# A quantised feed-forward block: the first scale before the block switch, the second pass by tiles, unread products between the passes, and the rounding of later chunks of x on another engine

## What was changed

The maximum of x, its turn and spread, the first scale with its inverse, the rounding of chunk 0 (now on VectorE) and the scaled weights' factors move to the end of the first block, as does the load of the silu table. In the first pass GpSimd no longer rounds x: ScalarE rounds chunk c + 2 after tile 3 of chunk c, and GpSimd zeroes the padding rows of `hid` chunk by chunk. Between the passes TensorE runs 18, 3 and 6 products that nobody reads. In the second pass chunk 0 is rounded and clamped tile by tile (tile 0 on VectorE, the others rounded on ScalarE) and chunk 1 by halves, and the down products of these chunks go tile by tile; ScalarE's rounding of later chunks comes after a scaling, one chunk further ahead.

The declarations moved to the first block (`top`, `lead`, `row`, `scl`, `inv`, `magic`, `sga`, and the semaphores F) and the constant `HALVES = (0, NI // 2)` are left out here.

```diff
@@ -1132,6 +1144,13 @@
 
                     schedule(pe, head, tick, tail)
 
+                    pe.wait_ge(F["constants"], 2)
+                    pe.wait_ge(S["osum_read"], 2 * NB)
+                    pe.wait_ge(F["top_ready"], 1)
+                    nc.tensor.transpose(osum[0:1, 0, 0:P], top[:, 0:1], ident[:]).then_inc(F["top_turned"], 1)
+                    pe.wait_ge(F["top_found"], 1)
+                    mm(osum[:, 1, 0:1], row[:], lead[:, 0:1]).then_inc(F["top_spread"], 1)
+
                 @block.scalar
                 def _(act):
...
@@ -1449,6 +1468,9 @@
                         copy_x2(B[15], 1)
 
                     schedule(act, head, tick, tail)
+
+                    act.wait_ge(F["constants"], 2)
+                    nc.scalar.activation(first[:], magic[:], ACT.Silu)
 
                 @block.vector
...
@@ -1865,6 +1887,21 @@
 
                     schedule(ve, head, tick, tail, chain, 2 * NK + 3 + NG * 3)
 
+                    ve.wait_ge(S["amax_ready"], NB)
+                    nc.vector.tensor_reduce(top[:, 0:1], amx[:], AX.X, ALU.max).then_inc(F["top_ready"], 1)
+                    ve.wait_ge(F["top_turned"], 1)
+                    nc.vector.tensor_reduce(lead[:, 0:1], osum[0:1, 0, 0:P], AX.X, ALU.max).then_inc(F["top_found"], 1)
+                    ve.wait_ge(F["top_spread"], 1)
+                    nc.vector.tensor_scalar(scl[:, 0:1], osum[:, 1, 0:1], sig[:, 0:1], 1.0 / QMAX, ALU.mult, ALU.mult
+                                            ).then_inc(F["chain"], 1)
+                    ve.wait_ge(F["chain"], 1)
+                    nc.vector.reciprocal(inv[:, 0:1], scl[:, 0:1]).then_inc(F["inverse_ready"], 1)
+                    ve.wait_ge(F["inverse_ready"], 1)
+                    ve.wait_ge(S["x2T_copied"], CH // L)
+                    nc.vector.tensor_scalar(x2t[:, :, 0:CH], x2t[:, :, 0:CH], inv[:, 0:1], MAGIC, ALU.mult, ALU.add
+                                            ).then_inc(F["x_magic"], 1)
+                    nc.vector.tensor_scalar(sga[:], sgu[:], scl[:, 0:1], None, ALU.mult).then_inc(F["scale_ready"], 1)
+
                 @block.gpsimd
                 def _(pool):
                     nc.gpsimd.memset(ident[:], 0.0).then_inc(s_id, 1)
...
@@ -1879,6 +1916,8 @@
                     nc.gpsimd.memset(kst[SROWS:KROWS, :, :, :].rearrange("p a s q -> p (a s q)"), 1.0).then_inc(s_id, 1)
                     pool.wait_ge(s_id, 5)
                     nc.gpsimd.memset(magicp, MAGIC).then_inc(s_id, 1)
+                    nc.gpsimd.memset(magic[:], MAGIC).then_inc(F["constants"], 1)
+                    nc.gpsimd.memset(row[:], 1.0).then_inc(F["constants"], 1)
 
                     def power(dst, src, s):
...
@@ -2178,35 +2207,29 @@
             with nc.Block() as block:
                 @block.gpsimd
                 def _(pool):
-                    nc.gpsimd.memset(magic[:], MAGIC).then_inc(F["constants"], 1)
-                    nc.gpsimd.memset(row[:], 1.0).then_inc(F["constants"], 1)
-                    pool.wait_ge(F["constants"], 2)
-                    nc.gpsimd.memset(hid[ROWS[-1]:P, NI - 1, :], 0.0).then_inc(F["constants"], 1)
-
-                    def magic_of(c):
-                        v = x2t[:, :, cols(c)]
-                        nc.gpsimd.tensor_scalar(v, v, inv[:, 0:1], MAGIC, ALU.mult, ALU.add).then_inc(F["x_magic"], 1)
+                    nc.gpsimd.memset(hid[ROWS[-1]:P, NI - 1, cols(0)], 0.0).then_inc(F["constants"], 1)
 
                     pool.wait_ge(F["constants"], 3)
-                    pool.wait_ge(F["inverse_ready"], 1)
                     for c in range(NC):
-                        if 0 < c < NC - 1:
-                            magic_of(c + 1)
                         for t in range(1, NI, 2):
                             r = ROWS[t]
                             pool.wait_ge(F["ups_ready"], of(c, t))
                             nc.gpsimd.tensor_tensor(hid[0:r, t, cols(c)], ups[0:r, t // 2, :],
                                                     sil[0:r, t % 3, :], ALU.mult).then_inc(F["odd_ready"], 1)
+                            if c < NC - 1 and t == 3:
+                                made(pool, c, 3)
+                                nc.gpsimd.memset(hid[ROWS[-1]:P, NI - 1, cols(c + 1)], 0.0).then_inc(F["constants"], 1)
+                                pool.wait_ge(F["constants"], 4 + c)
 
                 @block.scalar
                 def _(act):
-                    act.wait_ge(F["constants"], 2)
-                    nc.scalar.activation(ups[:, 0, 0:1], magic[:], ACT.Silu)
                     act.wait_ge(F["inverse_ready"], 1)
-                    for c in range(2):
+                    def round_x(c):
                         v = x2t[:, :, cols(c)]
                         nc.scalar.activation(v, v, ACT.Identity, bias=magic[:], scale=inv[:, 0:1]
                                              ).then_inc(F["x_magic"], 1)
+
+                    round_x(1)
                     act.wait_ge(F["scale_ready"], 1)
                     for c in range(NC):
                         for t in range(NI):
@@ -2222,6 +2245,8 @@
                                     made(act, c - 1, t)
                                 nc.scalar.activation(ups[0:r, t // 2, :], gup[0:r, t % 3, 1, :], ACT.Copy,
                                                      scale=sga[0:r, 1, t:t + 1]).then_inc(F["ups_ready"], 1)
+                            if c < NC - 2 and t == 3:
+                                round_x(c + 2)
 
                     def hid_magic(v, s):
                         nc.scalar.activation(v, v, ACT.Identity, bias=magic[:], scale=inv[:, 1:2]).then_inc(s, 1)
@@ -2236,36 +2261,25 @@
                         last.then_inc(F["scaled"], 1)
 
                     act.wait_ge(F["inverse_ready"], 2)
-                    hid_magic(hid[:, 0:NI // 2, cols(0)], F["hid_halved"])
-                    hid_magic(hid[:, NI // 2:NI, cols(0)], F["hid_magic"])
-                    hid_magic(hid[:, :, cols(1)], F["hid_magic"])
+                    for t in range(1, NI):
+                        hid_magic(hid[:, t, cols(0)], F["tile_magic"])
+                    for a in HALVES:
+                        hid_magic(hid[:, a:a + NI // 2, cols(1)], F["tile_magic"])
+                    hid_magic(hid[:, :, cols(2)], F["rest_magic"])
                     act.wait_ge(F["scale_ready"], 2)
                     for c in range(NC):
-                        if c + 2 < NC:
-                            hid_magic(hid[:, :, cols(c + 2)], F["hid_magic"])
                         scale_down(c)
+                        if c + 3 < NC:
+                            hid_magic(hid[:, :, cols(c + 3)], F["rest_magic"])
 
                 @block.vector
                 def _(ve):
-                    done = [0]
+                    done = [1]
 
                     def link(ins):
                         done[0] += 1
                         ins.then_inc(F["chain"], 1)
                         ve.wait_ge(F["chain"], done[0])
-
-                    def scale_of(j):
-
-                        ve.wait_ge(F["top_turned"], j + 1)
-                        nc.vector.tensor_reduce(lead[:, j:j + 1], turned, AX.X, ALU.max).then_inc(F["top_found"], 1)
-                        ve.wait_ge(F["top_spread"], j + 1)
-                        link(nc.vector.tensor_scalar(scl[:, j:j + 1], spread, sig[:, j:j + 1],
-                                                     1.0 / QMAX, ALU.mult, ALU.mult))
-                        nc.vector.reciprocal(inv[:, j:j + 1], scl[:, j:j + 1]).then_inc(F["inverse_ready"], 1)
-
-                    nc.vector.tensor_reduce(top[:, 0:1], amx[:], AX.X, ALU.max).then_inc(F["top_ready"], 1)
-                    scale_of(0)
-                    nc.vector.tensor_scalar(sga[:], sgu[:], scl[:, 0:1], None, ALU.mult).then_inc(F["scale_ready"], 1)
 
                     def quantise(c):
                         ve.wait_ge(F["x_magic"], c + 1)
@@ -2278,8 +2292,8 @@
                     def largest(c, half):
 
                         t = half * NI // 2
-                        if c == 0:
-                            ve.wait_ge(F["constants"], 3)
+                        if half:
+                            ve.wait_ge(F["constants"], 3 + c)
                         made(ve, c, t + NI // 2 - 2)
                         made(ve, c, t + NI // 2 - 1)
                         nc.vector.tensor_reduce(hmx[:, half, c:c + 1], hid[:, t:t + NI // 2, cols(c)], AX.XY, ALU.max,
@@ -2303,23 +2317,45 @@
                     largest(NC - 1, 1)
                     ve.wait_ge(F["hid_max"], 2 * NC)
                     nc.vector.tensor_reduce(top[:, 1:2], hmx[:], AX.XY, ALU.max).then_inc(F["top_ready"], 1)
-                    scale_of(1)
+                    ve.wait_ge(F["top_turned"], 2)
+                    nc.vector.tensor_reduce(lead[:, 1:2], turned, AX.X, ALU.max).then_inc(F["top_found"], 1)
+                    ve.wait_ge(F["top_spread"], 2)
```

(111 more changed lines are left out.)

## The computation

```python
def _L0_ffn_ref(x, clip_x, clip_down, w_gate, w_up, w_down):
    ...
    def _act_fake_quant(x, clip_factor):
        scale = jax.nn.sigmoid(clip_factor) * jnp.max(jnp.abs(x)) / QMAX
        return jnp.clip(_ste_round(x / scale), -QMAX - 1.0, QMAX) * scale

    def _weight_fake_quant(w):
        scale = jnp.max(jnp.abs(w), axis=1, keepdims=True) / QMAX
        return jnp.clip(_ste_round(w / scale), -QMAX - 1.0, QMAX) * scale
    xq = _act_fake_quant(x, clip_x[0])
    gate = jnp.einsum('bsh,ih->bsi', xq, _weight_fake_quant(w_gate))
    up = jnp.einsum('bsh,ih->bsi', xq, _weight_fake_quant(w_up))
    h = _act_fake_quant(jax.nn.silu(gate) * up, clip_down[0])
    return jnp.einsum('bsi,hi->bsh', h, _weight_fake_quant(w_down))
h = _L0_tok_ref(x, ...)
h = h + _L0_attn_ref(_layernorm(h, axis=-1), ...)
h = h + _L0_ffn_ref(_layernorm(h, axis=-1), L0_ffn_clip_x, L0_ffn_clip_down, L0_ffn_w_gate, L0_ffn_w_up, L0_ffn_w_down)
return h
```

## The kernel as it stood

| what | us |
|---|---|
| time, median of 3 runs (lowest, highest) | 683.89 (682.65, 685.26) |
| the profiled execution's own time | 682.8 |
| its span in the profile | 681.0 |
| busy in the span: TensorE / VectorE / GpSimd / ScalarE | 601.2 / 538.4 / 447.5 / 386.5 |
| mixer and attention, to the end of the last copy into x2t | 0 to 566.77 |
| first gate product; end of the last up product | 571.91; 628.83 |
| first down product | 641.13 |

### Profiler output for the unedited kernel

The page is one execution under the profiler, slowest core; times in us unless marked ns, Lnnn a source line. Parts: engine busy times, 40 slices in busy tenths (PEclk is TensorE's granted clock), DMA queues, the critical chain, the costliest instruction groups (busy, mean ns, idle before and its releaser), DMA issues. The chain is left out here.

```text
span 681.0 us, 14226 instructions
## 1 busy us (share of the span) xinstructions
PE 601.2 (88%) x4490; PEld 368.4 (54%) x4490; DVE 538.4 (79%) x987; ACT 386.5 (57%) x729; POOL 447.5 (66%) x539
## 2 busy tenths in 40 slices
PE   5276889999999999999999999999988965888396
PEld 3153646566766666665767666666653632322143
DVE  2877587878879797888888797988876754899685
ACT  1541446555655656555656656565654645788593
POOL 6225377787887878796888878787876773676000
PEclk9669799999999999999999999999999995899599
DMA  8417255453726263444527162534347000000024
GB/s 237 124 37 180 94 94 145 105 147 72 176 61 171 79 139 124 93 149 99 153 64 185 54 162 88 128 124 93 116 72 188 2 1 0 2 0 1 0 93 155
DMA packets 95462, 68.23 MB, mean 100 GB/s; under 512 B 5056, under 2 KB 95168, under 8 KB 95424
## 3 DMA queue, kind: packets, MB, share of 16 engines
q1 hardware_dynamic: 95424, 67.75, 38.2%
HBM read 38.11 MB, written 29.36 MB: 99 GB/s over the span
## 5 line engine op out<-in xcount | busy, mean ns | idle before, releaser
L1529 DVE TENSOR_REDUCE nm<-rg 128x2 f32<-128x512 f32 x256 | 165.1, 684 | 20.2 <-PE rg L490 18.5
L1170 ACT ACTIVATE pr<-ex 128x512 f32<-128x512 f32 x256 | 138.4, 593 | 71.7 <-PE ex L490 69.2
L1926 POOL TENSOR_TENSOR pair<-pr 128x1024 f32<-128x1024 f32 x64 | 151.1, 2361 | 7.6 <-ACT pr L1170 7.5
L490 PE MATMUL rg<-kst,qst 96*128 96x256 bf16 x512 | 92.3, 278 | 8.9 <-DVE nm L1529 6.5
L490 PE MATMUL ex<-qst,kst 98*128 98x256 bf16 x512 | 78.6, 273 | 1.1 <-ACT pr L1170 0.6
L490 PE MATMUL osum<-pr,vs 128*32 128x256 f32 x1024 | 75.3, 388 | 1.6 <-DVE tt L1557 1.6
L490 PEld LDWEIGHTS rg<-kst,qst 96*128 96x128 bf16 x512 | 37.7, 98 | 63.0 <-DVE nm L1529 42.0
L490 PE MATMUL gen<-ewt,ekv 128*128 128x256 f32 x256 | 63.5, 393 | 0.1
L490 PEld LDWEIGHTS ex<-qst,kst 98*128 98x128 bf16 x512 | 45.0, 97 | 24.8 <-issue 11.1
L1569 DVE RECIPROCAL yw<-yw 128x256 f32<-128x256 f32 x32 | 56.1, 1753 | 1.1
L1951 POOL TENSOR_TENSOR spl<-rest,spl 128x512 bf16<-128x512 f32 x32 | 37.1, 1159 | 27.6 <-ACT spl L1233 27.2
(11 more groups left out here) (144 smaller groups left out, 1235.8 us busy)
## 6 DMA issues: line engine op xcount, KB each, us to landing
split_scratch<-spl SPq DMA_DIRECT2D x32, 384.0 KB, 2.9
qst<-split_scratch SPq DMA_DIRECT2D x32, 384.0 KB, 5.5
kst<-split_scratch SPq DMA_DIRECT2D x32, 384.0 KB, 6.9
split_scratch<-spl SPq DMA_DIRECT2D x32, 256.0 KB, 2.8
xts<-in_xt SPq DMA_DIRECT2D x16, 256.0 KB, 2.8
xns<-in_xn SPq DMA_DIRECT2D x16, 256.0 KB, 3.1
split_scratch<-spl SPq DMA_DIRECT2D x32, 128.0 KB, 2.0
out_h<-x2t SPq DMA_DIRECT2D x8, 512.0 KB, 2.9
```

Of the source, the lines that this page charges most:

```text
L490: return nc.tensor.matmul(o, a, b, start=start, stop=stop)
L1170: nc.scalar.activation(pr[:, u % 4, 2 * half:2 * half + 2, :], ex[:, half, :], ACT.Exp, scale=float(FH) ** -0.5).then_inc(S["exp_done"], 1)
L1529: nc.vector.tensor_reduce(nm[:, b[1] % 2, j // 4 % 2, c:c + 2], rg[:, n % 2, :].rearrange("p (s k) -> p s k", s=2), AX.X, ALU.max, negate= ...
L1926: nc.gpsimd.tensor_tensor(ps2[:, m % 2], pr[:, 2 * m % 4], pr[:, 2 * m % 4 + 1], ALU.add).then_inc(S["pair_ready"], 1)
```

## A guess before measuring

Serial small steps bound the first seam, VectorE the first pass, and a 4 us loop of ScalarE's work and two hidden buffers the second's later chunks. 1.6 + 0.3 + 2.7 = 4.6 us saved; forecast 679.5 us, range 676.8 to 683.0.

## On the chip

Change in run time: -0.39%.

The kernel after the change takes 681.16 us (median of 22 runs, 676.83 to 683.50) against 683.70 us before (22 runs): ratio 0.9961, 95% interval 0.9949 to 0.9973. That is 2.5 us less by the medians, 1.8 to 3.5 us by the interval. One of the 22 runs before took 2734.43 us; without it their median is 683.53 us. The profiled execution took 682.53 us and its span is 680.7 us, where the span before is 681.0 us: the two differ by only 0.3 us, so the profiles have to be read stage by stage.

What follows compares the result with a forecast made beforehand.

Steps and rivals of the forecast that it cites:

- The first seam, forecast 1.6 us: Last maximum of x to first gate product: most of block start, GpSimd's large memset and ScalarE's rounding go, 1.6 us saved.
- The first pass, forecast 0.3 us saved: First pass: ScalarE idles about 1.1 us a chunk, so the 1.19 us rounding fits in six chunks; 0.3 us saved.
- the forecast's way to a slower kernel: ScalarE limits first pass, six chunks grow 0.6 to 0.8 us; TensorE idles into low clock among single tiles: 684.5 us; slower 0.07.
- The second pass, forecast 2.7 us kept: Second pass with tiles of 512 instead of 1536 columns: 2.7 us kept at the end, after the unread products' 0.3 us.
- a lead of 5 us: Second pass: first product about 1.3 us after the inverse, chunk 1 done about 644.5 rather than 649.5; lead not kept.
- ScalarE's 4 us a chunk: Second pass, later chunks: ScalarE still rounds 3072 columns and scales for each, about 4 us apiece.
- the two buffers: Second pass: two hidden buffers tie VectorE, TensorE and the finish into a loop of the same 4 us.
- The unread products, forecast as a delay of 0.3 us at the spread: Second seam: the products nobody reads hold up the spread by some 0.3 us, already allowed for in the 2.7 us.

## Afterwards

### Why the direction was right, and where the sizes failed

The forecast was 679.5 us, 4.4 us less (its three terms add up to 4.6); measured were 2.5 us less. The direction was right, and so was the claim that the second pass brings the most, but two of its three terms failed in what they rested on, and that one of these two came near in size was luck.

**Main cause.** The gain is the second pass by tiles and the shorter first seam. The second pass with its unread products alone gave ratio 0.9973 (0.9948 to 0.9997). From the second inverse, the step that makes the second scale usable, to the last sum it takes 40.1 to 40.3 us in three profiles with unread products, 41.4 in a fourth and 39.6 without them, instead of 42.5 to 42.7. The early scale, with the rounding moved to ScalarE, gave 0.9982 (0.9962 to 1.0001) alone, which by the time is not told from no change; its stage shows the gain: the first seam, from the last maximum of x to the end of chunk 0's second clamp, takes 4.88 us instead of 6.0 to 6.2. The first pass seems to give some of it back: 62.0 to 62.7 us in three profiles with the moved rounding, 61.2 to 62.9 in four with GpSimd's. By the means of these profiles (the one of 39.6 left out) the stages give 1.3 us at the seam and 2.1 in the second pass and take 0.4 in the first: 2.9 us, inside the measured 1.8 to 3.5.

**The first seam, forecast 1.6 us: right, a little too large.** Against the kernel before's own profile it is 1.35 us. Most of it is the block start, as forecast: VectorE stood idle for 1.46 us behind the last maximum and now for 0.33 us, behind the rounding. VectorE's rounding took 0.75 us where 0.7 was assumed, against 1.19 us on ScalarE; the factors of 0.23 us now stand in the way, and the first clamp took 1.03 instead of 0.91 us.

**The first pass, forecast 0.3 us saved because ScalarE has room for the rounding: failed.** The room was read from chunks in the middle of the pass, where VectorE is full. There the forecast holds: the seven chunks behind the first took 47.7 us instead of 48.0 to 48.9, and six chunks longer by 0.6 to 0.8 us, the forecast's way to a slower kernel, did not come. In chunk 0 VectorE isn't full; it waits for ScalarE's silu. The moved rounding stands in front of the silu of tile 4 there, and VectorE's wait before that tile grew to 2.3 to 2.8 us, from 1.2 to 2.0. Chunk 0 took 8.5 to 9.3 us instead of 7.5 to 8.6; part of this spread is TensorE's clock, and at a like clock (0.67 to 0.70 in the 6 us behind chunk 0's clamp) it took 8.5 us instead of 7.5 to 7.6. With the rounding back on GpSimd chunk 0 fell to 7.9 us, which shows that cause. The pass as a whole got no shorter by that (62.5 us): VectorE then waited 0.66 us for GpSimd's rounding, and one clamp during chunk 2 took 1.38 us, as in the kernel before. The two kernels with GpSimd's rounding in which that clamp took 0.43 us passed in 61.2 and 61.4 us. Against these, the one kernel with ScalarE's rounding whose clock rose as early passed in 62.0 us, 0.6 to 0.8 us longer where 0.3 us less was forecast; but it is one profile against two, and the kernels' times don't show it. That the order of ScalarE's work matters more than its amount was shown by putting the same rounding behind the last tile: the kernel took 686.4 us, 0.4% more than before, as VectorE's clamps then met GpSimd's products in five chunks, which took 8.3 us each instead of about 6.8.

**The second pass, forecast 2.7 us kept of a lead of 5 us: near in size by luck, wrong in its reason.** The forecast had chunk 1 done 5 us sooner and half of that lost later, to ScalarE's 4 us a chunk and the two buffers. Measured is the other way round. The first product came 4.8 us sooner after the inverse, but chunk 1 was done only 2.5 us sooner (12.2 instead of 14.8 us after it). From there to the last sum every one of the eight kernels profiled took 27.94 to 28.20 us, so the lead at the end of chunk 1 stays to the end nearly in full. The failed step is to carry the lead of the first product unchanged through the 24 products of chunks 0 and 1: they took 10.7 us from the first's start to the last's end, where they took 8.4 before. TensorE waits 2.4 us of that ahead of chunk 1. VectorE clamps chunk 1 in two halves whose first step costs 1.75 us each, as much as that of a whole chunk in one; this was already so for chunk 0's halves before, and the forecast has no term for it. And TensorE's clock falls while it waits for them.

**The unread products, forecast as a delay of 0.3 us at the spread: failed in place and kind.** They did not delay the inverse: from the end of the last maximum to the inverse it is 1.78 us with them and 1.88 to 1.96 without. Their cost comes later. With them the clock is at the high level (2.4 GHz, granted 1.00) for chunk 0's products, falls in TensorE's pause behind them, and is at 0.64 on average while chunk 1 is multiplied (0.50 to 0.66 in the other profiles with them). Without them it is at the low level (1.2 GHz, granted 0.50) through chunk 0, which waits for its tiles anyway, and back at 1.00 from 642 us on, so that chunk 1 is done 11.66 instead of 12.2 us after the inverse (12.2 to 13.2 in all profiles with them). So TensorE did run at the low clock among the single tiles there, as the forecast's way to a slower kernel had it, and chunk 1 was done sooner all the same. The kernel without them took 679.8 us, ratio 0.9946 (0.9921 to 0.9970); the times alone don't tell it from the whole change, the stages do, by 0.5 us, with one profile of it. The Trainium skill, "TensorE: Matmul & The Clock Gate", section "Why this matters for your kernels", says to avoid idle gaps between bursts of products lest the clock drops. The trace agrees that the clock dropped in a gap, here one of 2.4 us, and shows that filling one gap only moved the drop to the next.

**The first block, not in the forecast.** Its end lies anywhere from 565.4 to 569.5 us in eight profiles, as much as the whole forecast gain. It goes with when the first loads land and with the clock granted in the first 100 us: 0.80 on average in the three that ended last, 0.82 to 0.83 in the other five. The moved declarations and constants alone left the time where it was, ratio 0.9999 (0.9976 to 1.0022), so it is taken for chance and not for a cost of the change. It hides the gain in a pair of single profiles (spans of 681.0 and 680.7 us) and is no part of the median.

What stays open: why the clock rises at different times in chunk 0 from one execution to the next, why one clamp of the first pass took 0.43 us in some profiles and 1.38 in others of the same stage, and what chunk 1 would gain from pieces other than halves, which was not tried.

### What to carry to other kernels

Before moving work to an engine with room, look at that room in every chunk, the first above all: an engine that idles in the steady state can be the one waited for at the start. Follow a lead stage by stage to the point behind which the rest has a fixed length; only what is left there counts. Compare single profiles from one event of the kernel to the next, never by their spans, where the start scatters by more than the change.

### What the runs showed of the hardware

The first clamp step of 3 tiles of 512 columns took VectorE 1.75 us, as long as that of 6 tiles (1.75 us), while a single tile took 0.42 us; GpSimd was idle in that stretch. The Trainium skill, "VectorE: DVE Perf Modes", section "Mode 2×_2P — use both read ports for one tensor", says that the mode with two values a cycle splits a pattern along its outermost dimension, which has to be even, or odd and equal in source and destination. The trace agrees: the source of the half is three separate rows of 512 and its destination one row of 1536, and it goes at half the rate per column of the six rows.

VectorE's clamps of x took 0.68 and 0.43 us alone and up to 1.75 and 1.48 us beside GpSimd's products, while VectorE's maximum, about 1.74 us, was the same with and without them. The Trainium skill, "SBUF — State Buffer", section "Who interferes with whom", says that a VectorE operation in a mode that uses two ports and one of GpSimd exclude each other for the whole instruction, and that a reduction on this chip never contends. The trace agrees: with the rounding behind the last tile the clamps ended 0.55 and 0.28 us after the product they had met, and each of five chunks grew by 1.5 us.
